# Filler matrix products in TensorE's waits: two feed-forwards, two mixtures and the end of a delta-rule attention

### Which function is being tuned?

```python
x = x + 0.5 * fp4_ffn(layernorm(x), w_gate, w_up, w_down)      # width 352, blocks of 16 quantised to FP4
x = x + delta_attention(layernorm(x), ...)                     # 16 heads of 8, a scan over 8 sequences of 256
x = x + 0.5 * fp4_ffn(layernorm(x), w_gate, w_up, w_down)      # the same weights
x = x + 0.5 * moe_ffn(layernorm(x), ...)                       # 8 experts of width 256, one chosen, and a shared one
x = x + causal_attention(layernorm(x), ...)
x = x + 0.5 * moe_ffn(layernorm(x), ...)                       # the same weights

def fp4_linear(x, w):
    return jnp.einsum('bsk,nk->bsn', fp4_quant_dequant(x), fp4_quant_dequant(w))
# fp4_ffn
h = jax.nn.silu(fp4_linear(x, w_gate)) * fp4_linear(x, w_up)
return fp4_linear(h, w_down)
# moe_ffn: each token's routed part is that of its best expert
return shared + jnp.einsum('eth,te->th', y, onehot)
```

### Which lines change?

`keep_busy` gets a width. In both feed-forwards two units stand ahead of the gate and up products of the third and of the fourth pair; in the first one, five more ahead of the transposes of x. In both mixtures one unit stands ahead of the lanes, one of half width between each two of their four steps, and one behind them. The delta stage ends with four units of half width.

```diff
-def keep_busy(k, bank, count):
+def keep_busy(k, bank, count, width=BANK):
     for _ in range(count):
-        k.nc.tensor.matmul(bank, k.ident[:, :], k.ident[:, :].unsqueeze(1).to_broadcast([P, BANK // P, P]), start=True, stop=True)
+        k.nc.tensor.matmul(bank[:, 0:width], k.ident[:, :], k.ident[:, :].unsqueeze(1).to_broadcast([P, width // P, P]), start=True, stop=True)
...
                 if prepare:
                     prepare.on_tensor(pe)
+                    keep_busy(k, y[:, 0, :], 5)
                 else:
                     keep_busy(k, y[:, 0, :], 9)
                 turn_x(0, 0)
...
                 for j in range(PAIRS):
+                    if j < 2:
+                        keep_busy(k, (y, tp)[j][:, 0, :], 2)
                     if j + 2 < PAIRS:
                         gate_up(j + 2)
...
                 project(NB - 1)
+                keep_busy(k, ps[:, ORDER[0], 0].rearrange("p q n -> p (q n)"), 4, BANK // 2)
...
                 def token_numbers():
+                    keep_busy(k, shared_y[:, 1, :], 1)
                     pe.wait_ge(s_number, 2)
                     for t in range(TILES):
+                        if t % GROUP == 0 and t > 0:
+                            keep_busy(k, shared_y[:, 1, :], 1, BANK // 2)
                         pe.wait_ge(s_lane, t // GROUP + 1)
...
                     ins.then_inc(s_found, 1)
+                    keep_busy(k, shared_y[:, 1, :], 1)
```

### What did one profiled run look like?

How to read it: one execution, slowest core, us unless ns; L and a number is a source line. 1 busy time by engine, 2 the same in 40 slices (tenths; PEclk the granted TensorE clock), 3 DMA queues, 4 the chain that set the end, 5 groups by cost and what they waited for, 6 DMA issues and landing times. The chain is left out here.

```text
span 875.8 us, 16463 instructions
## 1 busy us (share of the span) xinstructions
PE 743.2 (85%) x6055; PEld 490.3 (56%) x6055; DVE 665.1 (76%) x1167; ACT 387.7 (44%) x701; POOL 381.1 (44%) x551
## 2 busy tenths in 40 slices
PE   0678988899998999878889976489999999798993
PEld 0456457788886998546555644234444444365562
DVE  7889877999997789998873339689999999165332
ACT  5224760111124731322362534068888878835351
POOL 3455014778876140155307746133333233302773
PEclk9999997999999999899999989579999999998997
DMA  3000000000000000320012223574000000002224
GB/s 89 0 1 1 1 1 1 1 1 1 3 1 1 1 2 0 98 83 1 1 49 54 52 82 113 161 138 91 9 9 10 10 10 9 10 5 59 53 55 118
DMA packets 33396, 30.28 MB, mean 35 GB/s; under 512 B 6598, under 2 KB 27654, under 8 KB 33318
## 3 DMA queue, kind: packets, MB, share of 16 engines
q1 hardware_dynamic: 29294, 22.19, 10.1%
q0 software_dynamic: 2944, 6.04, 3.0%
q10 hardware_dynamic: 1080, 1.00, 0.5%
HBM read 16.89 MB, written 10.35 MB: 31 GB/s over the span
## 5 line engine op out<-in xcount | busy, mean ns | idle before, releaser
L2274 DVE TENSOR_REDUCE blockmax<-c_bank 128x8 f32<-128x1024 f32 x144 | 173.2, 1220 | 22.4 <-PE c_bank L2406 18.2
L2335 ACT ACTIVATE PT<-c_bank 128x1024 f32<-128x1024 f32 x144 | 146.8, 1026 | 37.2 <-PE c_bank L2428 34.8
L2442 PE MATMUL c_bank<-PT,V 128*9 128x256 f32 (+1 forms) x1408 | 87.1, 345 | 3.7 <-ACT OT L2327 2.6
L2399 PE MATMUL c_bank<-KA,QA 48*128 48x128 bf16 (+3 forms) x608 | 60.6, 284 | 25.0 <-DMA KA<-PT 9.5
L2224 POOL TENSOR_SCALAR_AFFINE_SELECT PT<-PT 128x256 f32<-128x256 f32 x128 | 49.1, 406 | 70.7 <-ACT PT L2335 70.7
L1036 PE MATMUL sums<-prod,ident 128*128 128x128 f32 x512 | 67.6, 289 | 9.1 <-DVE prod L1109 8.2
L1036 PEld LDWEIGHTS sums<-prod,ident 128*128 128x128 f32 x512 | 62.3, 199 | 16.5 <-DVE prod L1109 12.8
L425 PE MATMUL gu_f<-gu_wT,xqT_f 128*128 128x352 f32 x128 | 49.4, 536 | 11.6 <-DVE h_f L344 9.7
L2428 PE MATMUL c_bank<-QA,KA 51*128 51x128 bf16 (+3 forms) x480 | 57.2, 301 | 0.9 <-DVE blockmax L2274 0.7
L1863 DVE TENSOR_TENSOR r_h_m<-r_silu_m,m_bank_m 128x256 f32<-128x256 f32 x46 | 19.4, 421 | 49.7 <-ACT r_silu_m L1761 49.7
L973 POOL TENSOR_TENSOR decayed<-decayed,outer 128x512 f32<-128x512 f32 x32 | 40.7, 1271 | 35.7 <-DVE outer L1128 35.7
(11 more groups left out here) (384 smaller groups left out, 1758.0 us busy)
## 6 DMA issues: line engine op xcount, KB each, us to landing
scaled_rows<-xs_m SPq DMA_DIRECT2D x8, 256.0 KB, 2.2
back_m<-routed_results SPq DMA_DIRECT2D x8, 256.0 KB, 3.8
qk_parts_dram<-PT SPq DMA_DIRECT2D x8, 256.0 KB, 3.0
qk_parts_dram<-PT SPq DMA_DIRECT2D x4, 384.0 KB, 3.3
QA<-qk_parts_dram SPq DMA_DIRECT2D x6, 256.0 KB, 4.6
KA<-qk_parts_dram SPq DMA_DIRECT2D x6, 256.0 KB, 6.3
m_gu<-in_rt_gate SPq DMA_DIRECT2D x1, 1024.0 KB, 5.9
m_gu<-in_rt_up SPq DMA_DIRECT2D x1, 1024.0 KB, 8.5
```

The costliest lines, as they stand in the source:

```text
L2274: nc.vector.tensor_reduce(blockmax[:, h % 2, :, HALFQ * n:HALFQ * (n + 1)], slot_of((1, m)).rearrange("p b (n c) -> p b n c", c=P), AX.X, ...
L2335: nc.scalar.activation(PT[:, u % PRING, :, :], slot_of((0, u)), ACT.Exp, scale=SCALE).then_inc(s_pt, 1)
L2399: ins = nc.tensor.matmul(out[:, b, n * P:end * P], QA[at, h, PLACE[i] * P:(PLACE[i] + 1) * P], KA[at, h, spot * P:(spot + end - n) * P], s ...
L2442: ins = nc.tensor.matmul(O[32 * g:32 * g + DH + 1, f * P:f * P + n], V[:, b, j, h, :], PT[:, u % PRING, b, o:o + n], start=(a % len(VALUES ...
```

### How long did it take before?

| what | value |
|---|---|
| time, median of 3 | 874.3 us (874.19 to 879.45) |
| the profiled execution's own time | 877.57 us |
| its span | 875.8 us |
| mean granted TensorE clock | 0.945 of full |
| TensorE busy (matmul) | 743.2 us, 85% |
| VectorE busy | 665.1 us, 76% |
| ScalarE busy | 387.7 us, 44% |
| GpSimd busy | 381.1 us, 44% |

### What did the forecast say?

VectorE's chain was taken to bound the feed-forwards, TensorE the mixtures from the lanes on. Mixtures 3.4, second feed-forward 1.8 and first 2.0 sum to 7.2 us, so 867 us, 8 times in 10 between 861.5 and 873.

### Did it help?

Run time stayed within half a per cent, down by 0.38%.

| what | before | after |
|---|---|---|
| median, 20 runs of each side by side | 879.12 us | 874.88 us |
| ratio to before, 95% interval | | 0.9962 [0.9945, 0.9979] |
| span of the profiled execution | 875.8 us | 874.2 us |
| mean granted TensorE clock | 0.945 | 0.955 |

The kernel before repeats between 872.7 and 881.4 us, so gains are told as ratios: 0.9962 of 879 us is 3.3 us (1.8 to 4.8 by the interval), less than half of the 7.2 us that were forecast. The forecast time of 867 us also started from 874.3 us, the median of three runs; over twenty runs the kernel before has 879.12 us, so 4.8 us of the distance to 874.88 lie in the starting point and not in the change.

What follows compares the result with a forecast made beforehand.

Steps and rivals of the forecast that it cites:

- the openings: Starts of both feed-forwards: units ahead keep the clock up, VectorE waits less for the first h; 1.2 and about 1 us.
- a fall of the clock: At seven places with units: at half clock, 1.9 us a unit, they outlast waits by one to two us; about 884 us.
- The pairs: Units ahead of later pairs' products in both feed-forwards: at full clock VectorE's later waits shrink, 0.8 us in each.
- The mixtures: Shared products behind the lanes run at full clock: about 1.9 us each, less some 0.2 us; together 3.4 us.

### Why was the prediction half wrong?

**The main cause.** The change gained 3.3 us (0.9962 of the kernel before) where 7.2 us were forecast, because the units (products of `keep_busy`, there only to keep TensorE working) at the openings of the feed-forwards cost what the units ahead of the third and fourth pairs gave. With the units ahead of the first x and at the delta stage's end left out, the same kernel took 0.9911 of the time before, about 7.8 us less; with those two alone it took 1.0049, about 4.3 us more. That 7.8 us lie near the 7.2 of the forecast is luck: without the openings' 2.2 us the forecast came to 5.0.

**How the openings cost.** The prediction gave the second feed-forward's opening 1 us and the first one's 1.2 us, since VectorE would no longer wait for the first h. That step came true: its waits of 2.37 and 1.10 us went, and the first h began 2.5 and 1.2 us sooner. The failed step is what came next. (x is quantised in four groups of tiles and h in eight pairs.) TensorE was done with the first groups sooner and then waited for x's third group, which GpSimd finished no sooner: the wait grew from 0.55 to 3.29 us in the first feed-forward and from 1.83 to 3.30 us in the second. The granted clock fell to 0.50 in it, 1.2 GHz, and the second pair's eight products took 4.8 us, where they take 2.5 at 2.4 GHz. VectorE, which bounds this stage, then stood still 3.67 and 3.72 us where it had not waited at all. The prediction named a fall of the clock as a danger only where units were put in, and priced it as units that outlast their waits; in the feed-forwards that never happened in the traces: the third and fourth pairs' products began no later after VectorE's read of h than before. It did not follow the time saved to TensorE's next wait, which had no unit.

Two runs show that it is this wait. With three more units ahead of x's third group, the wait shrank to 0.72 us, the products took 2.53 us, and the feed-forwards took 72.7 and 71.4 us instead of 75.3 and 74.2; the kernel took 0.9930 of the time before, an interval that overlaps the change's. And with the openings alone the wait was 3.29 and 3.30 us in the two feed-forwards of one execution: the clock held in the first, 2.53 us for the products, and fell in the second, 4.90 us; where it held, the feed-forward took 73.63 us instead of 74.80, the 1.2 us of the forecast. So the wait makes the fall likely, not certain; it came in five of six feed-forwards traced with such a wait.

The order of issue has a part in it. By the kernel's own semaphores six of the second pair's eight products need only x's first group and VectorE to have read the banks for the first h, which it had done at 30.94 us in the first feed-forward after the change; the kernel issues all eight behind the transposes of the third group, which began at 32.68 us. No run tried another order.

The Trainium skill ("TensorE: Matmul & The Clock Gate", section "HAM oscillation — how this bites in real kernels") tells of a kernel in which each wait for data between bursts of matmuls drops the clock again, so that the price is paid at every such wait and not once. The trace of the change agrees: after 6.0 us of units the first eight products of the first feed-forward ran at full clock (2.60 us), and behind one wait of 3.29 us the next eight ran at 0.50; one such wait of the six held the clock. In its section "Part 1: The HAM clock gate" the same page of the Trainium skill says that the point at which the clock rises differs between runs of one kernel. The traces agree: with no units ahead of them, the first eight products took 5.03, 4.24, 4.56 and 5.03 us in four traces.

**The pairs.** Forecast 1.6 us for both feed-forwards, with a doubt whether the clock would hold. It held behind the units: TensorE's remaining wait before the fourth pair was 1.85 us, and that pair's products ran at full clock. The units alone took 0.9951 of the time before, an interval of 2.2 to 6.4 us, and by stages 2.4 us (74.80 to 73.56 and 72.60 to 71.42). The mechanism was right and the term too small.

**The mixtures.** Forecast 3.4 us, 1.7 in each; the units there alone took 0.9973, 2.4 us (0.3 to 4.4 by the interval), and the two stages together 182.0 to 183.1 us in five traces with them, 184.7 to 185.3 in three without. The four shared products went from 3.78 to 1.98 us in the second mixture as forecast, and the lanes weren't held up. The second mixture gave 1.75 us, the first only 0.83. The term was too large because the end of the stage isn't TensorE's. In the first mixture VectorE could copy TensorE's last result 1.8 us sooner after the stage's start (77.18 us instead of 78.97), but GpSimd's last scatter of results began only 0.97 us sooner (79.24 instead of 80.21). That the second mixture met its 1.7 us is luck: sixteen more shared products, which the prediction had not counted, went from 2.96 to 1.95 us, the last copy came 2.7 us sooner, and the last scatter, 2.1 us sooner, began 79.07 us after the stage's start, near the first mixture's 79.24. GpSimd's timeline in the first mixture before the change (the stage starts at 436.19 us), with VectorE's last copy:

```profile
513.85 0.97 POOL L1580 DMA_INDIRECT routed_results<-results_m,target_m  x1 [0.68 <-DVE results_m L1840]
515.16 0.29 DVE L1840 COPY results_m<-m_bank_m 128x128 f32<-128x128 f32 x1 [1.35 <-PE m_bank_m L1667]
516.40 0.97 POOL L1580 DMA_INDIRECT routed_results<-results_m,target_m  x1 [0.31 <-issue]
```

and after it (from 437.98 us):

```profile
515.16 0.29 DVE L1848 COPY results_m<-m_bank_m 128x128 f32<-128x128 f32 x1 [1.35 <-PE m_bank_m L1675]
515.95 0.97 POOL L1584 DMA_INDIRECT routed_results<-results_m,target_m  x1 [0.30 <-issue]
517.22 0.97 POOL L1584 DMA_INDIRECT routed_results<-results_m,target_m  x1 [0.30 <-issue]
```

Before, GpSimd waited for results, as "DVE results" in the brackets says; after, it issues its last scatters one each 1.27 us without waiting for results, and is still issuing when TensorE is done. Its 23 gathers and 23 scatters became the next limit. The Trainium skill ("DMA: Bandwidth & Descriptors", section "SWDGE vs HWDGE vs iDMA") says that a DMA issued from GpSimd has its descriptors made there by software; the 0.97 us of GpSimd per scatter fit that. A shorter GpSimd queue was not tried, so that this limit took the missing 0.9 us of the first mixture is read from the traces alone.

### What carries over to other kernels?

Follow the time that a filler saves to the engine's next wait: a wait whose end is set by another engine grows by just what was saved, and if nothing fills it, the clock can fall there instead. Fill waits as a chain or leave the slow start (here the slow first products had filled the next wait themselves), and look first whether the work behind the wait needs what the engine waits for. And where a stage ends on another engine's queue, a gain on TensorE counts only down to that queue.

### What did the runs show of the hardware?

- A wait of 3.3 us can leave the clock at 1.00 or take it to 0.50 in one and the same execution (2.53 and 4.90 us for equal products). The length of a wait alone doesn't decide: ahead of the third pair of the second feed-forward, the clock went to 0.50 behind a wait of 1.97 us in the kernel before, and stayed at 1.00 behind one of 1.86 us with the openings' units alone. Stages that the change hardly touches vary too: the delta attention, touched only by four units at its end in some of the kernels, took 271.9 to 276.3 us in the eight traces.
- Products at half clock can be useful as filler: 5.0 us of them ahead of x's third group cost VectorE one wait of 2.37 us, while 2.6 us at full clock and an empty wait in which the clock fell cost 3.7 (0.98 where it held).
- The profile gives a granted clock of 1.00 from 26 to 31 us in the kernel before, where the first eight products took 5.03 us; behind units they took 2.60. Early in this program the durations tell the clock, and the granted clock does not.
